# Ternary weights made beside the cross attention, with row factors in two parts

### What does this kernel compute?

```python
x = x + _L0_xattn_ref(_layernorm(x), ctx_2048, mask_BxS2_bk0)     # 128 keys a block
x = x + _L0_ffn_ref(_layernorm(x), w_gate, w_up, w_down)          # ternary weights
x = x + _L1_xattn_ref(_layernorm(x), mask, ctx_2048, Wq, Wk, Wv, Wo, gate)
x = x + _L1_ffn_ref(_layernorm(x), gate_w, w1, w2, w3)            # 12 experts, top 2

def _weight_quant(w):                      # w_gate, w_up, w_down: 512 x 2048 each
    scale = 1.0 / jnp.clip(jnp.mean(jnp.abs(w)), 1e-5)
    return jnp.round(jnp.clip(w * scale, -1.0, 1.0)) / scale

def _act_quant(x):                         # of the rms-normed rows
    scale = 127.0 / jnp.clip(jnp.max(jnp.abs(x), axis=-1, keepdims=True), 1e-5)
    return jnp.round(jnp.clip(x * scale, -128.0, 127.0)) / scale
```

### What does the change do?

- The loop of the first stage is written out step by step. A chunk of weights is loaded in each of steps 0 to 11, x a step ahead, and the magnitudes of chunk n are summed in step n+1. In step 13 the means are made.
- A chunk is rounded in one pass (times the inverse mean, plus the magic number, in place), ten of them on VectorE and two on GpSimd, in steps 14 to 18. ScalarE then takes the sign of the rounded number less the magic number, which replaces both clipping passes.
- The greatest magnitude of a centred row: GpSimd subtracts the mean from a block, VectorE reduces it in one pass. Before, VectorE made the maximum and the minimum of x. Mean and variance now come from VectorE.
- The row factors are worked out for blocks 0 to 7 by GpSimd in step 16 of the first stage, ahead of its work on block 14 in step 17, and for blocks 8 to 15 in the feed-forward network, behind the first row factor of block 0 and ahead of the first split.

```diff
+FIRST = 8
...
+def all_steps(lag, step):
+
+    for t in range(B + lag):
+        step(lambda k: Batch(None, t - k) if 0 <= t - k < B else None, t)
+
...
+        def finish_scales(link, batches, weights_known):
+
+            g = nc.gpsimd
+            hi, a, b = (t[:, batches] for t in (xmax, u16[0], u16[1]))
+            r, v, sq, half = rstd[:, batches], var[:, batches], t16[2][:, batches], root[:, batches]
+            link(g.tensor_scalar(vare[:, batches], v, LN_EPS, None, ALU.add))
+            link(g.tensor_tensor(r, vare[:, batches], half, ALU.pow))
+            link(g.tensor_tensor(sq, r, r, ALU.mult))
+            link(g.tensor_tensor(a, sq, v, ALU.mult))
+            link(g.tensor_scalar(a, a, RMS_EPS, None, ALU.add))
+            link(g.tensor_tensor(b, a, half, ALU.pow))
+            link(g.tensor_tensor(r, r, b, ALU.mult))
+            link(g.tensor_tensor(hi, hi, r, ALU.mult))
+            link(g.tensor_scalar(hi, hi, Q_EPS, None, ALU.max))
+            link(g.tensor_tensor(a, hi, half, ALU.pow))
+            link(g.tensor_tensor(a, a, a, ALU.mult))
+            link(g.tensor_tensor(a, a, r, ALU.mult))
+            link(g.tensor_scalar(qs[:, batches], a, 127.0, None, ALU.mult))
+            link(g.tensor_scalar(hi, hi, 1.0 / 127.0, None, ALU.mult))
+            weights_known()
+            link(g.tensor_scalar(c1[:, batches], hi, wmean[:, 0:1], None, ALU.mult))
+            link(g.tensor_scalar(c2[:, batches], hi, wmean[:, 1:2], None, ALU.mult))
+            link(g.tensor_tensor(c2sq[:, batches], c2[:, batches], c2[:, batches], ALU.mult))
+            return g.tensor_scalar(c2sq[:, batches], c2sq[:, batches], 1.0 / F, None, ALU.mult)
+
         early, late = slice(0, EARLY), slice(EARLY, B)
...
+            SUMMED = 3 * WN + 1
+            by_dve = {14: (0,), 15: (2,), 16: (4, 5), 17: (6, 7, 8), 18: (9, 10, 11)}
+            by_pool = {14: (1,), 15: (3,)}
+            signed = {14: (0,), 15: (1, 2), 16: (3, 4, 5), 17: (6, 7, 8), 18: (9, 10, 11)}
+            order_dve, order_pool = (sum(d.values(), ()) for d in (by_dve, by_pool))
...
             @block.sync
             def _(sp):
-                def load_weights(m, c=0, b=None, stage=0):
-
+                def load_x(b):
+                    sp.dma_start(x[:, b, :], x_in[b]).then_inc(x_loaded[b % 4], 16)
+
+                def load_weights(n):
+                    m, c = divmod(n, WN)
                     k = (KT, KT, FT)[m]
-                    tiles = bass.ds(b.at(k // WN, -k * stage) if stage else c * (k // WN), k // WN)
+                    tiles = slice(c * (k // WN), (c + 1) * (k // WN))
                     sp.dma_start(raw[m].rearrange("p (k f) -> p k f", k=k)[:, tiles, :], w_srcs[m][:, tiles, :])\
-                        .then_inc(raw_loaded[m], 16)
-
-                def step(at, stage):
+                        .then_inc(raw_loaded[m][c], 16)
+
+                load_x(0)
+
+                def step(at, t):
+                    if t + 1 < B:
+                        load_x(t + 1)
                     if b := at(0):
-                        settle(sp, root_set)
-                        wait(sp, p1_stats, b.at(1, -1))
-                        sp.dma_start(b.of(x), x_in[bass.ds(b.at(1), 1), :, :].rearrange("a p d -> (a p) d"))\
-                            .then_inc(x_loaded[b.p], 16)
-                    if b := at(1):
-                        settle(sp, root_set)
                         wait(sp, p1_scores, b.at(1, -1))
-                        n = bass.ds(b.at(1), 1)
-                        sp.dma_start(ctxT[b.p][:], ctxT_in[n, :, :].rearrange("a (k p) m -> p (a k) m", p=P))\
+                        sp.dma_start(ctxT[b.p][:], ctxT_in[b.off].rearrange("(k p) m -> p k m", p=P))\
                             .then_inc(ctxT_loaded[b.p], 16)
-                        if b.i is None and b.off == 0:
-
+                        if t == 0:
                             sp.dma_start(mask_words[:], mmask_in.rearrange("b m -> (b m)").partition_broadcast(P))\
                                 .then_inc(mask_loaded, 16)
-                    if b := at(2):
-                        settle(sp, root_set)
+                    if b := at(1):
                         wait(sp, p1_read, b.at(1, -1))
-                        sp.dma_start(ctxn[b.p][:], ctx_in[bass.ds(b.at(1), 1), :, :].rearrange("a p d -> (a p) d"))\
-                            .then_inc(ctxn_loaded[b.p], 16)
-                    if (b := at(0)) and b.i is None and b.off in (2, 3):
-                        for c in range(2):
-                            load_weights(0, 2 * (b.off - 2) + c)
-                    if (b := at(0)) and stage in (1, 2):
-                        load_weights(stage, b=b, stage=stage)
-                run_steps(sp, 3, step, (WN, 2 * WN, 3 * WN))
+                        sp.dma_start(ctxn[b.p][:], ctx_in[b.off]).then_inc(ctxn_loaded[b.p], 16)
+                    if t < 3 * WN:
+                        load_weights(t)
+                all_steps(1, step)
...
-                def step(at, stage):
+                def magnitude(n):
+                    m, c = divmod(n, WN)
+                    act.wait_ge(raw_loaded[m][c], 16)
+                    wait(act, w_abs, n)
+                    nc.scalar.activation(scrap, raw[m][:, c * WCH:(c + 1) * WCH], ACT.Abs,
+                                         accum_out=wsum[:, m, c:c + 1]).then_inc(w_abs, 1)
+
+                def sign(n):
+
+                    m, c = divmod(n, WN)
+                    if n in order_pool:
+                        act.wait_ge(w_round_pool, order_pool.index(n) + 1)
+                    else:
+                        act.wait_ge(w_round_dve, order_dve.index(n) + 1)
+                    s = slice(c * WCH, (c + 1) * WCH)
+                    nc.scalar.activation(tern[m][:].rearrange("p k f -> p (k f)")[:, s], raw[m][:, s], ACT.Sign,
+                                         bias=unmagic[:, 0:1]).then_inc(w_signed, 1)
+
+                def step(at, t):
...
-                run_steps(act, 3, step, (WN, 2 * WN, 3 * WN))
-                for m in range(3):
-                    act.wait_ge(w_inv, 1)
-                    for c in range(WN):
-                        s = slice(c * WCH, (c + 1) * WCH)
-                        nc.scalar.activation(raw[m][:, s], raw[m][:, s], ACT.Copy, bias=MAGIC,
-                                             scale=winv[:, m:m + 1]).then_inc(w_rounded, 1)
+                    if 1 <= t < SUMMED:
+                        magnitude(t - 1)
+                    if t == SUMMED:
+                        act.wait_ge(w_ones, 2)
+                    for n in signed.get(t, ()):
+                        sign(n)
+                all_steps(3, step)
...
+                def round_weights(n):
+                    m, c = divmod(n, WN)
+                    s = slice(c * WCH, (c + 1) * WCH)
+                    nc.gpsimd.tensor_scalar(raw[m][:, s], raw[m][:, s], winv[:, m:m + 1], MAGIC, ALU.mult, ALU.add)\
+                        .then_inc(w_round_pool, 1)
+
+                def step(at, t):
...
-                run_steps(pool, 0, step)
-
-                link, g = Link(pool, pre_link), nc.gpsimd
-                pool.wait_ge(p1_done, B)
-                finish_stats(link, slice(0, B))
-
-                link(g.tensor_tensor(xmax[:], xmax[:], mean[:], ALU.subtract))
-                g.tensor_tensor(xmin[:], mean[:], xmin[:], ALU.subtract).then_inc(pre_ends, 1)
-                link(g.tensor_tensor(rstd[:], vare[:], root[:], ALU.pow))
-
-                link(g.tensor_tensor(t16[2][:], rstd[:], rstd[:], ALU.mult))
-                link(g.tensor_tensor(u16[0][:], t16[2][:], var[:], ALU.mult))
-                link(g.tensor_scalar(u16[0][:], u16[0][:], RMS_EPS, None, ALU.add))
-                link(g.tensor_tensor(u16[1][:], u16[0][:], root[:], ALU.pow))
-                link(g.tensor_tensor(rstd[:], rstd[:], u16[1][:], ALU.mult))
-                pool.wait_ge(pre_absmax, 1)
-                g.tensor_tensor(xmax[:], xmax[:], rstd[:], ALU.mult).then_inc(pre_normed, 1)
-                pool.wait_ge(pre_recip, 1)
-                link(g.tensor_tensor(qs[:], u16[0][:], rstd[:], ALU.mult))
-                link(g.tensor_scalar(qs[:], qs[:], 127.0, None, ALU.mult))
-                link(g.tensor_scalar(xmax[:], xmax[:], 1.0 / 127.0, None, ALU.mult))
-                pool.wait_ge(w_mean, 1)
-                link(g.tensor_scalar(wd127[:], wmean[:, 2:3], 1.0 / 127.0, None, ALU.mult))
-                link(g.tensor_scalar(c1[:], xmax[:], wmean[:, 0:1], None, ALU.mult))
-                link(g.tensor_scalar(c2[:], xmax[:], wmean[:, 1:2], None, ALU.mult))
-                link(g.tensor_tensor(c2sq[:], c2[:], c2[:], ALU.mult))
-                g.tensor_scalar(c2sq[:], c2sq[:], 1.0 / F, None, ALU.mult)
+                    if b := at(3):
+                        pool.wait_ge(p1_done, b.at(1, 1))
+                        wait(pool, p1_ends, b.at(1, -1))
```

(131 more changed lines are left out.)

10 lines of the change are left out of this document (1 added, 9 removed).

### What does the profiler show before the change?

One profiled execution on the slowest core, in us unless ns is written; L12 is line 12 of the kernel. 1 busy time (PEld: TensorE's weight loads), 2 busy tenths in 40 slices (PEclk: granted clock), 3 DMA queues, 4 the chain that ended last, 5 costly groups with the idle time before them and its releaser, 6 DMA issues. The chain is left out here.

```text
span 1123.0 us, 25920 instructions
## 1 busy us (share of the span) xinstructions
PE 910.5 (81%) x8712; PEld 565.4 (50%) x8712; DVE 843.1 (75%) x1649; ACT 723.5 (64%) x1270; POOL 521.2 (46%) x569
## 2 busy tenths in 40 slices
PE   4662388999984799999999999999999999724920
PEld 3341133444442366666666666666666666513710
DVE  6898689888881377888788878878887879845536
ACT  2567465776671497778877887787777878602610
POOL 1014453000013557755865585568556854324750
PEclk9886689999996999999999999999999999965965
DMA  9960220000002811011101010100111000035669
GB/s 326 378 193 10 75 76 1 0 0 0 0 1 64 296 31 34 14 41 35 44 13 40 33 32 21 40 33 19 32 36 39 12 32 22 11 128 155 210 231 364
DMA packets 56495, 87.69 MB, mean 78 GB/s; under 512 B 5104, under 2 KB 27632, under 8 KB 55408
## 3 DMA queue, kind: packets, MB, share of 16 engines
q1 hardware_dynamic: 50288, 70.09, 18.4%
q0 software_dynamic: 3840, 12.59, 3.3%
q10 hardware_dynamic: 2304, 4.20, 1.0%
HBM read 59.06 MB, written 27.79 MB: 77 GB/s over the span
## 5 line engine op out<-in xcount | busy, mean ns | idle before, releaser
L897 POOL TENSOR_TENSOR sm<-sm,mx 128x512 f32<-128x512 f32 x128 | 138.0, 1099 | 103.4 <-DVE mx L1099 97.5
L973 ACT ACTIVATE pT<-bank 128x512 f32<-128x512 f32 x256 | 139.0, 599 | 31.5 <-PE bank L1247 31.5
L968 ACT ACTIVATE sm<-sm 128x512 f32<-128x512 f32 x256 | 151.0, 641 | 9.4 <-POOL sm L897 9.2
L1247 PE MATMUL bank<-ident_f,sm 128*128 128x128 f32 x1024 | 136.9, 274 | 2.9 <-ACT sm L968 2.5
L1247 PEld LDWEIGHTS bank<-ident_f,sm 128*128 128x128 f32 x1024 | 116.2, 141 | 25.2 <-ACT sm L968 6.7
L1094 DVE TENSOR_TENSOR sm<-bank,amask 128x512 f32<-128x512 f32 x128 | 82.3, 684 | 36.3 <-PE bank L1237 35.2
L1106 DVE TENSOR_REDUCE mx<-bank 128x4 f32<-128x512 f32 x128 | 82.2, 684 | 16.2 <-PE bank L1237 16.2
L556 POOL TENSOR_TENSOR rr<-sc,root 128x1 f32<-128x1 f32 x16 | 8.8, 551 | 172.3 <-DVE sc L642 172.3
L1260 PE MATMUL bank<-pT,vaug 128*32 128x128 f32 x2048 | 82.5, 279 | 0.0
L1110 DVE TENSOR_TENSOR sm<-bank,mx 128x512 f32<-128x512 f32 x128 | 81.7, 680 | 0.0
L1099 DVE TENSOR_REDUCE mx<-sm 128x4 f32<-128x512 f32 x128 | 81.1, 675 | 0.0
(11 more groups left out here) (283 smaller groups left out, 2373.8 us busy)
## 6 DMA issues: line engine op xcount, KB each, us to landing
yrows<-oad SPq DMA_DIRECT2D x32, 256.0 KB, 3.1
attn_w<-yrows SPq DMA_DIRECT2D x16, 512.0 KB, 9.6
w_raw<-experts_dram SPq DMA_DIRECT2D x16, 288.0 KB, 2.9
wsplit<-w_two SPq DMA_DIRECT2D x16, 288.0 KB, 2.1
w_all<-wsplit SPq DMA_DIRECT2D x2, 2304.0 KB, 12.5
x<-x_dram SPq DMA_DIRECT2D x16, 256.0 KB, 5.7
ctxT<-ctxT_dram SPq DMA_DIRECT2D x16, 256.0 KB, 5.9
ctxn<-ctx_dram SPq DMA_DIRECT2D x16, 256.0 KB, 5.7
```

The source lines that it names most:

```text
L897: nc.gpsimd.tensor_tensor(sm4[n % 4][:], sm4[n % 4][:], bc(mx4[n % 4][:].rearrange("p (h a) -> p h a", a=1), [P, 4, P]), ALU.subtract).the ...
L968: nc.scalar.activation(sm4[n % 4][:], sm4[n % 4][:], ACT.Exp).then_inc(exp_done, 1)
L973: nc.scalar.activation(pT[n % 4][:].rearrange("p h q -> p (h q)"), bank[BP[n % 2]][:], ACT.Copy)\
L1247: ins = nc.tensor.transpose(bank[BP[n % 2]][:, j * P:(j + 1) * P], sm4[n % 4][:, j, :], ident_f[:])
```

### How long did it take before?

| | us |
|---|---|
| median of 3 runs (lowest, highest) | 1125.24 (1123.9, 1125.81) |
| the profiled execution: its time | 1124.77 |
| its span in the trace | 1123.0 |
| busy in the span: TensorE / VectorE / ScalarE / GpSimd | 910.5 / 843.1 / 723.5 / 521.2 |
| 98 to 127 us: VectorE / ScalarE / GpSimd / TensorE busy | 22.33 / 19.86 / 26.35 / 0.00 |
| first and last start of the 64 hidden products of the feed-forward network | 133.1, 329.0 |

### Faster or slower?

About level: a run takes 0.46% less time than it did.

| | before | after |
|---|---|---|
| median (lowest, highest) of 5 runs, us | 1125.81 (1123.9, 1125.95) | 1119.61 (1118.02, 1121.9) |
| ratio, 95% interval | | 0.9954 (0.9943, 0.9964) |
| span of the profiled execution, us | 1123.0 | 1117.1 |
| feed-forward network: its first instruction, its last hidden product | 127.21, 329.0 | 115.74, 321.6 |
| first load of the third stage | 346.90 | 338.05 |

A forecast was written before the change was run, and what follows sets the result against it. The prediction took the loads to bound the first stage's steps and GpSimd's row factors to delay its end; a network start 12 us earlier, less about 4 us given back, gave 1117 us, 8 times in 10 between 1108 and 1123.

The forecast's parts named there:

- The steps: First stage: loads at 379 GB/s let a step shrink from 5.3 to 4.9 us; means at about 72 us, 23 earlier.
- The end of the first stage: Border to the network: GpSimd's row factors hold up the last roundings, last sign near 115, network starts 12 us earlier.
- What goes back: Network: second row factors (12 us) and split (6 us) between the first two row factors return about 4 us.
- The sum: Whole kernel: network starts 12 us earlier, about 4 us go back there, giving 1117 us.
- The way to lose: GpSimd's small operations at 1.7 us beside VectorE: stage ends near 126, network loses 20 us, 1142 us; slower: 0.08.

### Why was the prediction right?

I predicted 1117 us (1108 to 1123) and a faster kernel; it took 1119.61 against 1125.81.

**The main cause.** At the border of the two stages two tails run side by side behind the last block: ScalarE's twelve passes over the weights and GpSimd's chain of row factors. Before, ScalarE's passes ended at 117.9 us, VectorE's clipping behind them at 125.3, after it had once waited 3.43 us for GpSimd, and GpSimd's chain ended last, at 126.9:

```profile
110.19 7.67 ACT L321 ACTIVATE attn_w<-attn_w,winv 128x2048 f32<-128x2048 f32 x4
...
119.27 0.17 DVE L444 TENSOR_SCALAR xmax<-xmax 128x16 f32<-128x16 f32 x1 [3.43 <-POOL xmax L357]
...
124.57 0.69 DVE L437 TENSOR_SCALAR wd_t<-wd_t 128x2048 bf16<-128x2048 bf16 x1
...
126.61 0.25 POOL L367 TENSOR_SCALAR c2sq<-c2sq 128x16 f32<-128x16 f32 x1
```

The change has the means of the weights at 70.5 us in place of 94.8. With that it puts the work on the weights and half of the row factors beside the last four blocks, and the other half into the network, and the feed-forward network starts at 115.74 in place of 127.21 us. Both moves are needed. With all roundings (on VectorE alone) and signs put back behind the last block, and nothing else changed, the kernel took 1125.9 us (network from 121.87); with the row factors put back into one chain at the end it took 1124.2 us (network from 123.25). The kernel before took 1124.5 us beside these two. The tail that was put back then ends last, and what is left of the earlier start goes to the costs below.

**The steps.** I said that a step would shrink from 5.3 to 4.9 us only, because the loads run at their limit, and that the means would be there at about 72 us with 3 us of waiting for TensorE. The first twelve steps took 4.86 us each, the loads moved 380 GB/s, the means came at 70.5, and TensorE waited 2.2 us. (Twelve steps of 1.83 MB at 379 GB/s are 57.9 us, 4.8 a step, and not the 58.7 I wrote; it changes nothing.) That VectorE set the step before and the loads set it after shows in the traces: before, a step took 5.1 to 5.3 us whether 379 GB/s were moved or 195; after, ScalarE waited 9.5 of 28 us for chunks of weights.

**The end of the first stage.** I said that the signs would take some 8 us a step beside the blocks, that GpSimd's chain ahead of block 14 would take 17 us and hold up the last three roundings, and that the last sign would end near 115, 12 us earlier for the network. The chain took 14.8 us, ScalarE waited 4.82 us for the rounding behind it, the last sign ended at 115.44, and the network started 11.5 us earlier. That the chain was the cause is shown by the kernel in which VectorE rounds ahead of its reduction of the centred block, so that the last roundings no longer stand behind the chain: the wait fell to 0.17 us, the last sign ended at 109.9 and the network started at 111.71. That the end came out within half a us is in part luck: without the chain I had it at 111, and the chain held it up by 5.5 us, not 4.

**What goes back.** I said that about 4 us would go back in the network, because the second chain and a split of the third stage's weights stand between two row factors. From its first hidden product (VectorE's `h<-sg,bank`) to its last the network took 200.0 us in place of 195.9. With the splits one step later it took 196.2 and the kernel 1115.9 us.

**The rest, and the term that was missed.** The sum was 8 us, and about 6 were measured (6.2 by the medians, 5.2 by the ratio). Through the network the sum held: 11.5 less 4.1. Behind it, where I had nothing, two more terms of opposite sign lie in the traces, and they make up the rest (11.5 less 4.1, plus 1.5, less 3.0 is 5.9, the difference of the two spans). TensorE's clock stayed up behind the last hidden product, where it had fallen before, which gave 1.5 us (17.9 to 16.4 us from that product to the third stage's first load). And from that load to the end the changed kernel took 779.1 and 779.3 us in two traces, the kernel before 776.1 and 777.2. Of these 3 us, some 1.9 are one wait of ScalarE in the third stage's last passes, at a transfer whose input is ready. It is no work of the change: with 49 instructions that do nothing put ahead of ScalarE's first stage, the changed kernel had no such wait, took 776.9 us over that stretch and 1117.65 us in all, in one run. But it is not the whole of the 3 us either: the kernel with the splits one step later has the wait and took 776.4. What else moves in that stretch stays open. So does what brings the wait: with 15 such instructions, the number by which I had counted the change to lengthen ScalarE's program, the kernel before showed none; in each of the six traces with the wait, and in none of the four without, a load of instructions (8 KB, of the DMA kind "instruction") starts inside the gap.

**The way to lose.** I gave a slower kernel 8 in 100, by way of GpSimd's small operations at 1.7 us each beside VectorE. Beside VectorE's roundings some did take 1.11 to 1.14 us in place of 0.20 to 0.26, and two powers 2.54 and 2.61 in place of 1.66 and 1.80; but only while roundings ran, so the chain took 14.8 us where it took 10.5 in the network. The Trainium skill's page "SBUF — State Buffer", section "Who interferes with whom", says that a VectorE operation in a two-port mode and a GpSimd operation shut each other out for a whole instruction. The trace agrees with that in both directions: GpSimd's small operations took 1.1 us beside VectorE's roundings of about 1.3, and VectorE's normalization took 1.68 us beside GpSimd's 2.82 us rounding, and 0.54 without it.

### What carries over to other kernels?

Before work is moved off a border of stages, list every chain that ends at that border: shortening one is worth nothing beyond the next. Work that goes into the middle of a pipeline must not stand ahead of what the pipeline waits for on that engine; here two chains on GpSimd, each in front of something small that others waited for, cost about 4 us apiece at that place in the trace. Shorter compute steps shorten a stage only down to what its loads take (here from 5.3 to 4.9 us a step); beyond that they make room for such work. And a gain at one place is to be followed to the end of the trace: of each of those 4 us, 1.4 to 1.6 were lost again a little later to a lower TensorE clock.

### What was not expected of the hardware?

TensorE's granted clock. In the 8 us behind the last hidden product the rows of the kernel before and of the changed kernel are (stretch, its length, busy us and instructions of TensorE, its weight loads, VectorE, ScalarE and GpSimd, granted clock, DMA share, GB/s; then the timeline of the same sixteen products with the down weights, of which one record is missing in the second):

```profile
329.00:337.00 8.00, 5.27 (x32) 2.56 (x30) 6.38 (x17) 3.93 (x5) 4.76 (x11) 0.81 0.01 3
334.62 4.96 PE L734 MATMUL bank<-wd_t,hqT 128*128 128x512 bf16 x16 [2.73 <-DVE x L672]
```

```profile
321.60:329.60 8.00, 5.36 (x37) 2.85 (x37) 6.40 (x17) 3.94 (x5) 4.75 (x11) 1.00 0.00 1
327.09 3.63 PE L778 MATMUL bank<-wd_t,hqT 128*128 128x512 bf16 x15 [2.59 <-DVE x L716]
```

TensorE is busy for 5.3 and 5.4 of the 8 us with the same program, and starts 32 products in the one and 37 in the other: at a granted clock of 0.81 it runs a part of the stretch at 1.2 GHz, at 1.00 all of it at 2.4. The sixteen products took 4.96 and 3.63 us, which is 1.3 of the 1.5 us. It was the same in repeats: three traces of the kernel before and of its shifted form have 17.9 us from the last hidden product to the third stage's first load, three of the changed kernel and of its shifted form 16.4. Of the four edits, the one without rounding beside the blocks has 1.00 and 16.45 us; the other three, among them the kernel that differs from the changed one only in the order of VectorE's roundings, have 0.81 to 0.84 and 17.8 to 18.0. What decides it was not tried.

A wait of 1.9 us on ScalarE, hundreds of microseconds behind the last line that was changed, came and went with instructions that do no work. In each trace that has it, a load of instructions starts inside it, and in no other trace does one start there; that the load makes the wait is not shown.
